# Attention and a factored 3x3 convolution: warm-up products on ones from VectorE, and three pieces of side work moved

**Trace summary.** The page is one execution under the profiler, slowest core; times in us unless marked ns, Lnnn a source line. Parts: engine busy times, 40 slices in busy tenths (PEclk is TensorE's granted clock), DMA queues, the critical chain, the costliest instruction groups (busy, mean ns, idle before and its releaser), DMA issues.

```text
span 277.2 us, 3692 instructions; the slowest of 8 cores (275.8 to 277.2 us)
## 1 busy us (share of the span) xinstructions
PE 269.2 (97%) x1188; PEld 221.0 (80%) x1188; DVE 211.4 (76%) x349; ACT 176.3 (64%) x225; POOL 173.2 (62%) x153
## 2 busy tenths in 40 slices
PE   6999989999999999999999999999999999999994
PEld 5877768888788888888888888888888887777892
DVE  2578798998768776895898599677667695978884
ACT  2568677977758676776777677674466488514641
POOL 6675387779977974765667276747353279805413
PEclk9999999999999999999999999999999999999999
DMA  6940400050205104120503131050000000000016
GB/s 192 298 163 2 102 13 1 4 127 7 57 8 128 54 4 107 30 57 1 134 3 59 43 90 23 1 133 1 22 1 0 19 1 21 0 0 0 5 63 240
DMA packets 14723, 15.34 MB, mean 55 GB/s; under 512 B 8048, under 2 KB 8304, under 8 KB 14704
## 3 DMA queue, kind: packets, MB, share of 16 engines
q1 hardware_dynamic: 14560, 14.85, 20.6%
q10 hardware_dynamic: 144, 0.26, 0.3%
HBM read 7.41 MB, written 2.13 MB: 34 GB/s over the span
## 4 chain that ended last, share of the span: by engine, by line
PE 93%; DVE 3%; DMA 2%; issue 1%; ACT 0%; POOL 0%; SPq 0%
PE ob L955 11%; PE st L929 11%; PE st L936 11%; PE ob L951 10%; PE ob L952 10%; PE ring L918 10%; PE ring L294 4%; PE ring L295 4%; PE ring L296 4%; PE st L997 2%; DMA x<-x 2%; DVE nmax L1355 1%; PE st L294 1%; DVE pl L1283 1%; PE st L295 1%; PE st L296 1%
## 5 line engine op out<-in xcount | busy, mean ns | idle before, releaser
L587 POOL TENSOR_TENSOR pl<-pf,ph 128x512 fp32r<-128x512 f32 x64 | 85.3, 1336 | 59.6 <-ACT ph L755 58.6
L1355 DVE TENSOR_REDUCE nmax<-ring 128x1 f32<-128x512 f32 x120 | 80.1, 683 | 19.9 <-PE ring L918 18.7
L755 ACT ACTIVATE ph<-st 128x1024 fp32r<-128x1024 f32 x64 | 65.7, 1026 | 32.6 <-PE ob L955 32.6
L752 ACT ACTIVATE pf<-st 128x1024 f32<-128x1024 f32 x64 | 65.8, 1028 | 20.9 <-PE st L936 12.6
L1283 DVE TENSOR_TENSOR pl<-pf,ph 128x512 fp32r<-128x512 f32 x64 | 67.8, 1061 | 0.6 <-issue 0.6
L955 PE MATMUL ob<-pl,v 128*128 128x512 f32 x128 | 50.6, 395 | 0.5 <-DVE pl L1283 0.5
L929 PE MATMUL st<-qa,ka 128*128 128x512 f32 x128 | 51.0, 399 | 0.0
L936 PE MATMUL st<-qb,kb 65*128 65x512 f32 x128 | 50.9, 398 | 0.0
L951 PE MATMUL ob<-ph,v 128*128 128x512 f32 x128 | 50.6, 395 | 0.0
L952 PE MATMUL ob<-ph,v 128*128 128x512 f32 x128 | 50.2, 392 | 0.0
L918 PE MATMUL ring<-ka,qa 128*128 128x512 f32 x120 | 48.4, 406 | 0.6 <-DVE nmax L1355 0.6
(11 more groups left out here) (264 smaller groups left out, 387.5 us busy)
## 6 DMA issues: line engine op xcount, KB each, us to landing
qa<-qs SPq DMA_DIRECT2D x28, 128.0 KB, 3.0
qb<-qs SPq DMA_DIRECT2D x14, 128.0 KB, 2.3
rbc<-bounce SPq DMA_DIRECT2D x14, 128.0 KB, 3.3
out<-x SPq DMA_DIRECT2D x7, 256.0 KB, 2.1
x<-x SPq DMA_DIRECT2D x3, 512.0 KB, 7.0
wo_raw<-out_w SPq DMA_DIRECT2D x4, 256.0 KB, 3.4
wo_raw<-query_w SPq DMA_DIRECT2D x1, 768.0 KB, 10.3
core_raw<-core_w SPq DMA_DIRECT2D x1, 576.0 KB, 11.1
```

The costliest lines, as they stand in the source:

```text
L587: pool.tensor_tensor(pl[:, g % 2, cols], pf[:, g % 2, cols], ph[:, g % 2, cols].bitcast(F32), ALU.subtract).then_inc(low_pool, 1)
L752: act.activation(pf[:, g % 2, :], scores, ACT.Exp).then_inc(exp_full, 1)
L755: act.activation(ph[:, g % 2, :], scores, ACT.Exp).then_inc(exp_hi, 1)
L1355: dve.tensor_reduce(nmax2[:, t, j:j + 1], ring_bank(item), AX.X, ALU.max, negate=True).then_inc(max_read, 1)
```

**Timings so far.**

- time, median of 3 runs: 279.31 us (279.02 to 280.05)
- the profiled execution's own time: 278.93 us
- its span, slowest core (core 2): 277.2 us
- spans of cores 0 to 7: 275.8, 276.7, 277.2, 276.5, 276.8, 276.4, 277.0, 277.1 us
- busy: TensorE, VectorE, ScalarE, GpSimd: 269.2 (97%), 211.4, 176.3, 173.2 us
- chain of waits, share of TensorE: 93%
- row of maxima into `qb`, issue to landing, 26 to 60 us: 1.9 us (median of 3)
- GpSimd's memset of all of `v1`: 0.80 to 1.75 us
- first statistics by VectorE: 4.11 to 4.81 us, second 5.45 to 6.14 us

**Computes.**

```python
# layer 0
h = gn(x)                                   # 32 groups
q = einsum('bnd,hkd->bnhk', h, query_proj);  k = h @ key_proj;  v = h @ value_proj
o = softmax(q k^T) v                        # 8 heads of 64
x = x + einsum('bnhv,dhv->bnd', o, out_proj)
# layer 1
w = einsum('pqhw,op,qi->oihw', core_tensor, last_factor, first_factor)
x = x + conv3x3(gn(x), w) + bias
```

**Patch.** The ones are written by VectorE in two halves instead of by GpSimd in one, and TensorE still waits for the first count of `ones_ready`. The first group of warm-up products has twelve instead of nine. Maximum 6 of subunit 1 is made and read at step (0, 2) instead of (0, 1), with the joining of that subunit's maxima at the end of VectorE's step (0, 2) instead of ahead of its subtraction. GpSimd splits the last factor's weights at step (1, 2) instead of (0, 1).

```diff
-    LAST_WEIGHTS_AT = (0, 1)
+    LAST_WEIGHTS_AT = (1, 2)
...
-    WARM_FIRST, WARM_BESIDE_NORM = 9, (2, 6, 2, 2, 1, 1, 1)
+    WARM_FIRST, WARM_BESIDE_NORM = 12, (2, 6, 2, 2, 1, 1, 1)
...
-            if s == 0 and k < 2:
-                return [(1, n) for n in ((2, 3, 4), (5, 6))[k]]
+            if s == 0 and k < 3:
+                return [(1, n) for n in ((2, 3, 4), (5,), (6, 7))[k]]
...
         def _(pool):
-            pool.memset(v1[:].bitcast(F32), 1.0).then_inc(ones_ready, 1)
...
+            dve.memset(v1[:, 0:HALF // P, :].bitcast(F32), 1.0).then_inc(ones_ready, 1)
+            dve.memset(v1[:, HALF // P:MT, :].bitcast(F32), 1.0).then_inc(ones_ready, 1)
             half_statistics(0, 0)
...
-                    if s + 1 < SUBS and k == 2:
+                    if 1 <= s < SUBS - 1 and k == 2:
                         join_max(s + 1)
                     if 1 <= g <= G:
                         low(g - 1)
...
                     for item in ahead:
                         reduce_max(*item)
+                    if (s, k) == (0, 2):
+                        join_max(1)
```

**Estimate beforehand.** TensorE was taken to set the end from about 13 us, busy 97% of the span. Start 0.3 us plus waits 1.04 us less 0.1 us made 1.2 us, so 278.1 us, range 277.1 to 279.3.

**Effect.** The kernel now needs 0.50% less time.

| | before | changed |
|---|---|---|
| time, median (22 runs each) | 279.79 us | 278.06 us |
| ratio, with 95% interval | | 0.9950 (0.9936 to 0.9965) |
| the profiled execution: own time, span of the slowest core | 278.93, 277.2 us | 278.33, 276.6 us |

What follows compares the result with a forecast made beforehand.

Steps and rivals of the forecast that it cites:

- TensorE is what ends the run, so only its waits count: From about 13 us TensorE, busy 97% of the span, sets the end; time comes only from start and idle stretches.
- The wait of 0.56 us behind maximum 6 and that of 0.48 us for VectorE's subtraction go: Steps after 34 us: both TensorE waits vanish, 1.04 us, less 0.1 us for joined maxima landing near 41.6 us.
- The split slows the one subtraction that runs beside it: Step (0, 2): VectorE's first subtraction took about twice its usual 0.69 us beside the weight split; TensorE waited 0.48 us.
- The split costs nothing at step (1, 2): Splitting the last factor's weights at step (1, 2) was to be free, since GpSimd has idle time there.
- Every core comes up to speed before the second group of warm-up products, and of the start 0.3 us counts: Start: earlier ones, twelve products; core 2 gains 1.5 us, but core 6 ended only 0.2 us earlier, so 0.3 us.
- The way to the other side: Start: cores staying slow finish twelve products 0.5 us after the statistics, maxima come 1 us late, ending near 279.8 us.

**Why the total was right and several of its steps were not.**

The main cause of the 1.4 us is in subunits 0 and 1, not in the start: with the three moves alone and the old start the kernel took 0.9957 of the time before (1.2 us less), with the new start alone 0.9989 (0.3 us less, interval 0.9977 to 1.000). TensorE no longer waits behind maximum 6, nor for a subtraction of VectorE that GpSimd's split of the last factor's weights had slowed, and by subunit 2 that brought 0.87 us on every core. Of the three moves, that of the last factor's weight split from step (0, 1) to step (1, 2) does most: alone it brought the scores of subunit 2 0.82 us nearer to the first scores, and all three together 0.87 us. That the forecast of 1.2 us came so near to the measured 1.4 us is luck in part: wrong sizes and missing terms nearly cancelled.

- **TensorE is what ends the run, so only its waits count.** Right. From the first scores to the first product of the second layer every core needed 219.11 us before and 218.02 us after, each the same within 0.09 us from core to core, and in the changed kernel the gain made by 52 us was never given back. The difference of this stretch, 1.09 us, is what the points below share out.
- **The wait of 0.56 us behind maximum 6 and that of 0.48 us for VectorE's subtraction go: 1.04 us, less 0.1 us because the joined row of maxima comes later.** Both waits went, and the net by the scores of subunit 2 was 0.87 us against 0.94 us forecast. The parts were sized less well. The row of maxima cost 0.26 us instead of 0.1 us, and a wait that the sum didn't have appeared: with maximum 6 out of the way TensorE came 0.34 us too early to the product that needs VectorE's first subtraction. That the net still came close is because a wait's record (0.56 us, 0.48 us) is shorter than what it cost between two starts (0.72 us, 0.65 us over the pace of 0.23 us). These four sizes make 0.77 us of the 0.87 us.
- **The split slows the one subtraction that runs beside it.** Too narrow, and this is the step that failed most. Its longer half (1.30 us on GpSimd) also pushed GpSimd's queue back, so that the next subtraction of VectorE met GpSimd's as well: 3.51 us for two that take 0.69 us each when the split is elsewhere. With everything changed but the split back at step (0, 1), VectorE's subtractions took 1.56 and 1.68 us. The kernel still had its whole 0.87 us at the scores of step (1, 2), then TensorE waited at 47 us for a maximum not yet read, and of the 1.09 us only 0.34 us were left. The moves don't add up: by subunit 2 the split alone gave 0.82 us, the new order with the new start 0.37 us, everything 0.87 us. Either cure took the wait for the subtraction away; only the moved split kept GpSimd's queue from falling back.
- The Trainium skill, "SBUF — State Buffer", section "SBUF: two separate sides", says that a VectorE instruction with two SBUF inputs and a GpSimd instruction that reads SBUF take turns on one pair of ports, whole instructions at a time, and that TensorE and ScalarE never wait there. The traces agree: the subtraction (two SBUF inputs) took 0.69 us alone and 1.56 us beside GpSimd, the reductions from PSUM 0.68 us in either case.
- **The split costs nothing at step (1, 2).** Not in every kernel. Moved there alone, it let 0.82 us arrive at the scores of subunit 2, but only 0.69 us at those of subunit 4. The move takes two instructions out from ahead of GpSimd's subtraction of step (1, 2), and that subtraction then began 0.48 us after its input instead of 0.13 us, of which more below.
- **Every core comes up to speed before the second group of warm-up products, and of the start 0.3 us counts.** The first part is wrong: on 10 of the 32 cores with the new start that were traced, two of the eight in the changed kernel, all twelve products followed each other at 0.43 us, the 1.2 GHz level, and the group means waited for them. On one core the statistics were done at 6.35 us and the means began at 6.81 us. On six of the ten the next two products were still slow in part (0.38 to 0.57 us between their starts, 0.31 to 0.34 us on the others). The ones also came 0.3 us earlier, not 0.5 us (1.52 us instead of 1.81 us), because VectorE starts its memset at 0.98 us. What is true is that no core stayed slow for long: by the eight products beside the first norm all 32 were at the pace of 0.23 us, and the first real product began after 11.5 us on 6 of 24 cores with the old start (latest 12.48 us) and on none of 32 with the new one (latest 11.29 us). Yet the first scores began at 31.08 us in the mean with the old start and at 31.00 us with the new (standard errors 0.13 and 0.10 us). On the latest cores the arrival of x has its part in that: in the changed kernel the core with its third tile 1.9 us later than another ended last, with first scores at 31.95 us. The forecast also took the core that ended 0.2 us before the slowest for the next one, where another ended only 0.1 us before it. So "0.3 us counts" equals the 0.3 us that the new start alone measured, but that is luck: the traces don't show where it would come from, and it can't be told from nothing.
- **Not in the sum: 0.32 us behind subunit 2.** Taking GpSimd's memset of `v1` away makes GpSimd's stream one instruction shorter. With the moves and the old start, GpSimd's subtraction of step (1, 2) began 0.46 us after its input, in the changed kernel 0.13 us, and with one GpSimd memset of the changed kernel cut in two, so that the stream had its old length, 0.48 us again; from the first scores to the second layer it was 218.34, 218.02 and 218.37 us. So 0.32 us of the 1.09 us need the start's change after all, by a way that had nothing to do with warm-up. They need the moved split too: the new start alone left that stretch at 219.11 us, and with everything but the moved split the part between subunits 2 and 4 took 25.93 us, as before (25.94 us), against 25.71 us with everything.
- **The way to the other side** (cores at the lower level finish the twelve products 0.5 us late, the maxima come 1 us late, the gain is eaten) was met in part. The products were late by 0.46 us on one core, and that was not hidden everywhere: on the five cores with twelve slow products whose VectorE did not wait for its third tile, the first scores began at 31.05 to 31.09 us, and at 30.42 to 30.79 us on the nine such cores that were up to speed sooner. But cores whose third tile comes late began at up to 31.95 us in the changed kernel, and one of them ended last. The row of maxima held TensorE for 0.26 us, not 1 us, which is less than the waits that went.

The account: 0.77 us from the moves with the old start, and 0.32 us more from the place in GpSimd's stream once the split is moved, are medians of the cores' traces. The remaining 0.3 us of the measured 1.4 us lie within the interval, and the start may hold them; that isn't settled. Nor was the memset by VectorE run apart from the twelve products, so which of the two would hold them is open.

**What to carry to other kernels.**

Where VectorE and GpSimd share work of two-input subtractions, side work on GpSimd costs not only beside itself: it shifts GpSimd's later share onto VectorE's, so ask what the queue looks like for the next steps, not only which record is long. Measure a wait between two starts, against the pace, rather than by the idle time that is recorded, and look for the wait that stands right behind the one that you take away. When cores start at different times, compare a stretch from one instruction to another on each core: here that resolved 0.1 us, where the timed runs needed 22 repetitions for 0.4 us.

**What the runs showed of the hardware that was not expected.**

A GpSimd instruction, the subtraction of step (1, 2), began 0.33 us later on every core when it stood one place further in the stream. Counted in the records from the first, the late one was the 65th of GpSimd's instructions in all three kernels where it was late (the three moves with the old start, the split moved alone, the changed kernel with one GpSimd memset cut in two; 24 cores, 0.46 to 0.48 us after its input) and the 64th in the changed kernel (8 cores, 0.13 us). It is the place and not the length of what stands ahead: as the 66th (the new start alone, and everything but the moved split) and as the 67th (the kernel before) it began 0.13 us after its input too. On every core of every kernel the DMA packets have a transfer of kind "instruction", 8 KB long, within 1.2 us of the start of the 65th: on core 5 it came at 50.61 us with the three moves and the old start, 0.63 us after the late 65th, at 51.17 us in the changed kernel, where the 65th began at 51.16 us without a delay right behind the 64th, and at 48.70 us in the kernel before, whose 65th began at 48.66 us. The Trainium skill, "Runtime: NRT & Kernel Launch", section "Instruction fetch mechanics", has instructions fetched in blocks by the sequencer with a mostly hidden cost at their borders; the transfers beside the 65th speak for such a border, and that the border is what delays it no run here shows.

The view's granted clock doesn't show the warm-up: in the kernel before, on core 2, it reads 1.00 while the products follow each other at 0.43 us, nearly twice the later 0.23 us. The stretch view of that core (stretch, busy time of TensorE, its weight loads, VectorE, ScalarE and GpSimd with counts, granted clock, DMA share, GB/s):

```profile
3.00:3.50 0.50, 0.50 (x3) 0.40 (x2) 0.00 (x0) 0.27 (x2) 0.36 (x2) 1.00 1.06 352
```
